# Pool work, weight turns, attention steps and mask order rearranged in the recurrent stages of a vision tower kernel

**Trace summary.** How to read it: one execution, slowest core, us unless ns; L and a number is a source line. 1 busy time by engine, 2 the same in 40 slices (tenths; PEclk the granted TensorE clock), 3 DMA queues, 4 the chain that set the end, 5 groups by cost and what they waited for, 6 DMA issues and landing times. The chain is left out here.

```text
span 688.3 us, 24929 instructions
## 1 busy us (share of the span) xinstructions
PE 576.5 (84%) x10766; PEld 502.1 (73%) x10766; DVE 485.2 (70%) x1409; ACT 395.9 (58%) x693; POOL 42.5 (6%) x49
## 2 busy tenths in 40 slices
PE   0886772863999999999999998689999998765996
PEld 0664551442999999999999866678988888763475
DVE  1324369776899988888888889566667765975566
ACT  1220377734878888888888621557776762652430
POOL 0000000004010000000000100031110110041000
PEclk9998976785899999999999999799999998985999
DMA  9800031030111111111111120200000000002000
GB/s 232 279 2 0 33 103 53 2 90 6 31 45 45 44 46 51 44 44 44 44 53 44 57 74 1 59 2 3 4 3 4 3 3 1 1 0 75 0 16 21
DMA packets 37292, 28.64 MB, mean 42 GB/s; under 512 B 3742, under 2 KB 34254, under 8 KB 37230
## 3 DMA queue, kind: packets, MB, share of 16 engines
q1 hardware_dynamic: 33508, 25.68, 12.7%
q10 hardware_dynamic: 3722, 2.10, 1.3%
HBM read 16.08 MB, written 1.96 MB: 26 GB/s over the span
## 5 line engine op out<-in xcount | busy, mean ns | idle before, releaser
L1177 PE MATMUL moe_ps<-moe_xm,expert_halves 128*128 128x74 f16 x3072 | 121.1, 201 | 10.9 <-DVE moe_xm L1332 10.8
L1177 PEld LDWEIGHTS moe_ps<-moe_xm,expert_halves 128*128 128x128 f16 x3072 | 114.1, 99 | 12.0 <-DVE moe_xm L1332 10.4
L1264 ACT ACTIVATE moe_gates<-moe_ps,expert_scale 128x1184 f32<-128x1184 f32 x64 | 79.9, 1248 | 17.2 <-PE moe_ps L1191 16.2
L1185 PE MATMUL moe_ps<-moe_state,expert_halves 128*128 128x74 f16 x1984 | 76.9, 196 | 0.0
L980 ACT COPY moe_ps<-expert_bias 128x1184 f32<-128x1184 f32 x64 | 73.4, 1148 | 2.1
L1185 PEld LDWEIGHTS moe_ps<-moe_state,expert_halves 128*128 128x128 f16 x1984 | 70.9, 97 | 0.0
L1341 DVE SCALAR_TENSOR_TENSOR moe_terms<-moe_gates 128x592 f32<-128x592 f32 x64 | 49.5, 773 | 6.6 <-ACT moe_gates L1264 2.1
L1191 PE MATMUL moe_ps<-moe_state,expert_halves 128*128 128x74 f16 x992 | 43.7, 196 | 0.0
L1350 DVE SCALAR_TENSOR_TENSOR moe_hf<-moe_gates 128x296 f32<-128x296 f32 x64 | 29.9, 467 | 14.5 <-ACT moe_gates L1272 14.5
L1650 PEld LDWEIGHTS thr_ps<-thr_h_hi,expert_halves 128*128 128x128 f16 x864 | 27.9, 96 | 15.3 <-DVE thr_h_hi L1917 15.2
L1650 PE MATMUL thr_ps<-thr_h_hi,expert_halves 128*128 128x32 f16 x864 | 32.9, 177 | 6.2 <-DVE thr_h_hi L1917 6.2
(11 more groups left out here) (384 smaller groups left out, 1322.3 us busy)
## 6 DMA issues: line engine op xcount, KB each, us to landing
hs<-moe_state SPq DMA_DIRECT2D x32, 148.0 KB, 2.2
moe_later<-moe_state SPq DMA_DIRECT2D x32, 148.0 KB, 2.2
front_region<-in_x_dram SPq DMA_DIRECT2D x6, 576.0 KB, 11.0
gates_f<-in_L_ffn_Wi_dram SPq DMA_DIRECT2D x1, 2048.0 KB, 19.0
gates_f<-in_L_ffn_Wh_dram SPq DMA_DIRECT2D x1, 2048.0 KB, 21.5
rel_pos_scores<-front_second SPq DMA_DIRECT2D x2, 528.0 KB, 3.0
front_second<-rel_pos_scores SPq DMA_DIRECT2D x8, 128.0 KB, 2.7
ffn_w<-in_L_ffn_w_dram ACTq DMA_DIRECT2D x2, 512.0 KB
```

Of the source, the lines that this page charges most:

```text
L1177: last = nc.tensor.matmul(dst, wgt[0][:, ex, q, :], rhs[k], start=False, stop=False, skip_group_check=True)
L1185: nc.tensor.matmul(dst, wgt[1][:, ex, q, :], state[:, 1 - s, 0, ex, :], start=False, stop=False, skip_group_check=True)
L1264: nc.scalar.activation(gates[:, g, :, 0:G, :].rearrange("p e q n -> p e (q n)"), ps[:, g * EG:(g + 1) * EG, 0:G * N], ACT.Tanh, scale=scal ...
```

**Old kernel.**

| | before |
|---|---|
| time, median of 3 | 691.24 us (691.07 to 691.61) |
| the profiled execution | 690.13 us, span 688.3 us |
| mean granted TensorE clock | 0.923 of full speed |
| busy: PE, DVE, ACT, POOL | 576.5, 485.2, 395.9, 42.5 us |
| routing block | about 146 to 169 us of the span |
| LSTM steps, then output products | 170 to 390, 390 to 435 us |
| start of the attention stage, first GRU tanh | 436.8, 444.88 us |
| step 0 and step 1 of the GRU, first VectorE operation | 446.14, 452.18 us |
| last GRU state, mixing, last stage's first operation | 571.78, 572.6 to 620.6, 622.03 us |

**Computes.**

```python
# L0_ffn: router, top 2 of 8 LSTM experts over the tokens of all images
logits = flat_x @ router_w + router_b
top_vals, top_idx = jax.lax.top_k(logits, K)
rw = jax.nn.softmax(top_vals, axis=1)
...
gates = xt @ Wi + h @ Wh + b                      # in every step
c = sigmoid(f_) * c + sigmoid(i_) * tanh(g_)
h = sigmoid(o_) * tanh(c)                         # output h @ Wo + bo
...
y = jnp.einsum('ken,nk,keno->no', mask, rw, out)

# L1_attn
x = x + gamaka_pe(T, D)[None]                     # positions
# GRU of four threads
r = sigmoid(xr + hr);  z = sigmoid(xz + hz);  n = tanh(xn + r * hn)
h = (1.0 - z) * n + z * h
...
scores = jnp.einsum('kbtd,kbsd->kbts', q, k) / sqrt(D)
attn = softmax(scores + mask[:, None], axis=-1)   # 0 <= t - s < cycle of the thread
attn_out = jnp.einsum('kbts,kbsd->kbtd', attn, v)
comb = jnp.concatenate([gru_out, attn_out], axis=-1)
beat = jnp.einsum('kij,kbtj->kbti', w_beat, comb)
thr = layer_norm(beat + x[None], norm_g[:, None, None, :], norm_b[:, None, None, :])
merged = jnp.moveaxis(thr, 0, 2).reshape(B, T, 4 * D)
out = jnp.einsum('ij,btj->bti', w_mix, merged)
return layer_norm(out + x, bn_g, bn_b)            # added to the residual by the caller
```

**Patch.**

- Routing block: the low half of the inputs (`x_lo`) is formed by VectorE, and Pool goes to the bias parts once the turned inputs (`xt`) are there.
- LSTM output block: VectorE masks parts 6 to 11 before it adds the rows of the second group; the bias tile is no longer filled with zeros by Pool, and the bias products read three rows of it where they read 128.
- GRU block: turns of the weights and of the second group of inputs come later, the local attention is shifted by one step, later input products go at other steps into another PSUM bank, the low half of the last inputs is formed at step 4.
- The constant shift (norm bias times mixing weights) was one row copied to all partitions and added to the inputs by Pool (`x1s`); it is now one row that a product with ones adds in the mixing. Pool's add of positions waits for less.
- Mixing block: the last bias is added to the residual during the GRU, Pool's part is on VectorE, ScalarE normalises the third group too, and a square-root table load is put at the end of ScalarE's GRU block.
- One clearing of semaphores, with its barrier, is left out ahead of the last stage.

```diff
         nc.gpsimd.tensor_copy(iota16[:], iota[:]).then_inc(S["iota16"], 1)
-        pool.wait_ge(S["x_hi"], 1)
-        nc.gpsimd.tensor_tensor(x_lo[:].rearrange("p (b s) -> p b s", s=TOK), by_image, x_hi[:].rearrange("p (b s) -> p b s", s=TOK), ALU.subtract).then_inc(S["x_lo"], 1)
+        pool.wait_ge(S["xt"], 3)
         pool.wait_ge(S["bo"], 32)
...
             nc.vector.tensor_copy(xt[:, at:at + wd], ps[:, n, 0:wd]).then_inc(S["xt"], 1)
+        v.wait_ge(S["x_hi"], 1)
+        nc.vector.tensor_tensor(x_lo[:].rearrange("p (b s) -> p b s", s=TOK), by_image, x_hi[:].rearrange("p (b s) -> p b s", s=TOK), ALU.subtract).then_inc(S["x_lo"], 1)
         v.wait_ge(S["lg"], 1)
...
         pool.wait_ge(s_gates[1], IMGS)
-        nc.gpsimd.memset(tw.ones, 1.0).then_inc(S["gru_pool"], 1)
-        nc.gpsimd.memset(tw.brow, 0.0).then_inc(S["gru_pool"], 1)
+        nc.gpsimd.memset(tw.ones[0:3, :], 1.0).then_inc(S["gru_pool"], 1)

...
                 recurrent_biases()
-            if m > KINDS and m % KINDS == 1:
-                rows(m // KINDS - 1)
-        rows(len(RANGES) - 1)
+            if m == KINDS + 1:
+                rows(0)
+        for r in range(1, len(RANGES)):
+            rows(r)

...
         sp.wait_ge(S["gru_parts"], 5)
-        sp.wait_ge(S["gru_pool"], 2)
+        sp.wait_ge(S["gru_pool"], 1)
         for k in range(3):
...
     CHUNK = 4
-    LATER = {0: 1, 1: 2, 3: 3, 4: 4, 7: 5, 10: 6, 13: 7, 16: 8, 19: 9}
+    LATER = {0: 1, 3: 2, 6: 3, 9: 4, 12: 5, 15: 6, 18: 7, 21: 8, 24: 9}
     with ExitStack() as ctx:
...
         x1 = st.sb("x1", [P, TILES, D])
-        x1s = st.sb("x1s", [P, TILES, D])
+        ones = st.sb("ones", [1, P])
+        shift_row = st.sb("shift_row", [1, D])
         ncols = st.sb("ncols", [P, 2 * K])
...
         ps = st.ps("ps")
-        names = ("const", "rows", "win", "bn", "pool", "v", "xt_tp", "xt", "m_mm", "m", "wtp", "wt", "ncols", "shift", "shift_mm", "shift_sb",
-     "xn", "x_hi", "x_lo", "xw", "xw_pad", "xn_mm", "xn_sb", "x1s", "table", "wm", "mask",
+        names = ("const", "rows", "win", "bn", "pool", "v", "xt_tp", "xt", "m_mm", "m", "wtp", "wt", "ncols", "shift_mm", "shift_sb",
+     "xn", "x_hi", "x_lo", "xw", "xw_pad", "xn_mm", "xn_sb", "x1", "gain", "table", "wm", "mask",
      "g_mm", "g", "v_mm", "v_sb", "th", "mn", "e", "rden", "p", "pt", "pt_sb", "ao", "ao_sb",
...
 nrows = sa.sb("nrows", [2 * K, P])
-shift = sa.sb("shift", [P, K, P])
-shift_row = sa.sb("shift_row", [P, D])
 win = sa.sb("win", [TW, K * TW])
...
         nc.gpsimd.memset(h_zero[:], 0.0).then_inc(S["pool"], 1)
+        nc.gpsimd.memset(ones[:], 1.0).then_inc(S["pool"], 1)
         nc.gpsimd.memset(xw[:, NTOK:WCOLS], 0.0).then_inc(S["xw_pad"], 1)
...
         pool.wait_ge(S["bn"], 48)
-        pool.wait_ge(S["x_lo"], 3)
-        nc.gpsimd.tensor_tensor(x1[:], x1[:], pos[:], ALU.add).then_inc(S["x1s"], 1)
-        pool.wait_ge(S["x1s"], 1)
-        pool.wait_ge(S["shift_sb"], 1)
-        nc.gpsimd.tensor_tensor(x1s[:], x1[:], shift_row[:].unsqueeze(1).to_broadcast([P, TILES, D]), ALU.add).then_inc(S["x1s"], 1)
+        pool.wait_ge(S["x_lo"], 2)
+        pool.wait_ge(S["xt"], 3)
+        nc.gpsimd.tensor_tensor(x1[:], x1[:], pos[:], ALU.add).then_inc(S["x1"], 1)
         for u in range(WINDOWS):
...
                 dst, w = bank_pair(bank, wd)[:, k, :, :], 3 * k + gate_no
-                nc.tensor.matmul(dst, tw.brow[:, w, :], tw.ones[:, 0:wd * B], start=(k == 0), stop=False, skip_group_check=True)
+                nc.tensor.matmul(dst, tw.brow[0:3, w, :], tw.ones[0:3, 0:wd * B], start=(k == 0), stop=False, skip_group_check=True)
                 for wgt, x in ((tw.wi_hi, x_hi), (tw.wi_lo, x_hi), (tw.wi_hi, x_lo)):
...
             for k in range(K):
-                last = nc.tensor.matmul(ps[:, N_BANK, k * B:(k + 1) * B], tw.brow[:, 3 * k + 2, :], tw.ones[:, 0:B], start=(k == 0), stop=False, skip_group_check=True)
+                last = nc.tensor.matmul(ps[:, N_BANK, k * B:(k + 1) * B], tw.brow[0:3, 3 * k + 2, :], tw.ones[0:3, 0:B], start=(k == 0), stop=False, skip_group_check=True)
             return last
...
                 dst = ps[:, bank, k * CHUNK * B:k * CHUNK * B + len(ts) * B]
-                nc.tensor.matmul(dst, tw.brow[:, 12 + k, :], tw.ones[:, 0:len(ts) * B], start=(k == 0), stop=False, skip_group_check=True)
+                nc.tensor.matmul(dst, tw.brow[0:3, 12 + k, :], tw.ones[0:3, 0:len(ts) * B], start=(k == 0), stop=False, skip_group_check=True)
                 for wgt, x in ((tw.wi_hi, x_hi), (tw.wi_lo, x_hi), (tw.wi_hi, x_lo)):
...
         def values(c):
-            pe.wait_ge(S["xn_sb"], 1 + sum(n < 3 * c + 2 for n in LATER))
+            pe.wait_ge(S["xn_sb"], 2)
             if c >= 1:
...
             pe.wait_ge(S["v_sb"], c + 1)
+            pe.wait_ge(S["xn_sb"], 1 + sum(n < 3 * c + 7 for n in LATER))
             for k in range(K):
...
         def shifts():
-            pe.wait_ge(S["shift"], 1)
+            pe.wait_ge(S["wt"], 6)
+            pe.wait_ge(S["xn_sb"], 3)
             for k in range(K):
-                last = nc.tensor.matmul(ps[:, T_BANK, 0:P], shift[:, k, :], wt[:, WM + k, :], start=(k == 0), stop=(k == K - 1))
+                last = nc.tensor.matmul(ps[0:1, T_BANK, 0:P], ncols[:, K + k:K + k + 1], wt[:, WM + k, :], start=(k == 0), stop=(k == K - 1))
             last.then_inc(S["shift_mm"], 1)
...
                 inputs_there(chunk_steps(LATER[n])[-1])
-                pe.wait_ge(S["xn_sb"], 1 + sum(i < n for i in LATER))
-                if n >= 3:
-                    pe.wait_ge(S["v_sb"], (n - 2) // 3 + 1)
+                if n == 0:
+                    pe.wait_ge(S["xt"], 2)
+                    new_input(V_BANK, LATER[n])
                 else:
-                    pe.wait_ge(S["xt"], 2)
-                new_input(V_BANK, LATER[n])
+                    if n == 3:
+                        pe.wait_ge(S["wt"], 6)
+                    elif n == 6:
+                        pe.wait_ge(S["shift_sb"], 1)
+                        pe.wait_ge(S["pt_sb"], 1)
+                    else:
+                        pe.wait_ge(S["pt_sb"], n // 3 - 1)
+                    new_input(T_BANK, LATER[n])

...
         last.then_inc(S["m_mm"], 1)
+
         def weights_turned(bank, at):
...
         inputs_turned(0)
-        weights_turned(1, WB)
-        weights_turned(3, WB + 4)
-        weights_turned(2, WM)
-        inputs_turned(1)
         inputs_there(1)
...
         new_bias().then_inc(s_n, 1)
-        pe.wait_ge(S["wt"], 6)
         inputs(1, 0).then_inc(s_z, 1)
...
         new_input(T_BANK, 0)
+        inputs_turned(1)
         inputs_turned(2)
...
                 new_bias()
-            c = n // 3
-            if n % 3 == 0:
-                if n == 0:
+            c, phase = (n - 1) // 3, (n - 1) % 3
+            if n == 0:
+                pe.wait_ge(S["xn_sb"], 1)
+                weights_turned(T_BANK, WB)
+            elif phase == 0:
+                if n == 1:
                     pe.wait_ge(S["xt"], 3)
                     pe.wait_ge(S["mask"], 2)
-                    pe.wait_ge(S["xn_sb"], 1)
-                if 2 <= c <= WINDOWS:
+                if 2 <= c:
                     attended(c - 2)
...
                     queries(c)
-            elif n % 3 == 1:
+                if n == 1:
+                    pe.wait_ge(S["wt"], 3)
+                    weights_turned(T_BANK, WB + 4)
+                if n == 4:
+                    shifts()
+            elif phase == 1:
                 if c < WINDOWS:
...
                     turned(c - 1)
+                if n == 2:
+                    pe.wait_ge(S["wt"], 5)
+                    weights_turned(T_BANK, WM)
             else:
...
                     values(c)
-                if n == 2:
-                    shifts()
-                if c == WINDOWS:
+                else:
                     attended(c - 1)
...

-        high(0)
-        for n, bank in enumerate((1, 3)):
+        def beat_weights(n):
             act.wait_ge(S["wtp"], 2 + n)
             for x in range(2):
-                nc.scalar.activation(wt[:, WB + 4 * n + x:WB + 4 * n + x + 3:2, :], ps[:, bank, :].rearrange("p (k x j) -> p k x j", k=2, x=2)[:, :, x, :],
+                nc.scalar.activation(wt[:, WB + 4 * n + x:WB + 4 * n + x + 3:2, :], ps[:, T_BANK, :].rearrange("p (k x j) -> p k x j", k=2, x=2)[:, :, x, :],
                                      ACT.Copy, scale=(0.5, 1.0)[x]).then_inc(S["wt"], 1)
-        act.wait_ge(S["wtp"], 4)
-        nc.scalar.copy(wt[:, WM:WM + K, :].rearrange("p k j -> p (k j)"), ps[:, 2, :]).then_inc(S["wt"], 1)
+
+        def mix_weights():
+            act.wait_ge(S["wtp"], 4)
+            nc.scalar.copy(wt[:, WM:WM + K, :].rearrange("p k j -> p (k j)"), ps[:, T_BANK, :]).then_inc(S["wt"], 1)
+
+        high(0)
         high(1)
...
             nc.scalar.activation(tn[:], npre[:], ACT.Tanh, scale=scale[:, 3:4]).then_inc(s_tn, 1)
-            c = n // 3
-            if n % 3 == 0:
```

(78 more changed lines are left out.)

**Estimate beforehand.** The kernel was taken as barrier-separated stages, each edit priced by what ends last in its stage. Terms -4.0-3.0+0+1.5-1.9+0.3-0.8=-7.9 took 691.24 to 683.3 us; predicted 683.5, between 680.0 and 687.5.

**Effect.** Change in run time: +5.6%.

The changed kernel takes 728.1 us (726.0 to 734.2, 4 runs) where the kernel before takes 691.15: a ratio of 1.056, 95% interval 1.053 to 1.060. It is 37 us slower; 683.5 was forecast.

A forecast was written before the change was run, and what follows sets the result against it.

The forecast's parts named there:

- three-row bias products stream the same columns and bring nothing: GRU loop in the attention stage: bias products over three rows stream unchanged columns, so no gain or cost was counted.
- The strongest contrary way named: Routing contention between Pool and VectorE, 0.2 us in each of 37 steps, start and table load: 693 us; slower 0.03.
- The routing block, -4.0 forecast: Routing stage: x_lo's subtraction leaves Pool, bias operations start earlier, VectorE ends the stage; about -4.0 us.
- start 9 us earlier: Routing stage: without the x_lo subtraction, Pool's six bias operations can start some 9 us earlier.
- what ends the block: Routing stage: VectorE would end it, with x_lo mostly in the idle time before its logits.
- The LSTM output block, -3.0 forecast: LSTM output stage: masks first removes TensorE's 2.38 us wait, and two small waits go; -3.0 us.
- The attention stage, about 0 forecast: Step 0 about 1.3 us later, Pool's 2.9 us position add inside it, other add gone -2.6; loop nets about 0.
- their term of 1 us: Attention stage: weight turns in steps 0 to 2 give about 1 us back.
- The table load, +1.5 forecast: Attention stage: the 1.28 us load, formerly hidden behind the barrier, stands ahead of it with the last attended copy; +1.5 us.
- The mixing, -2.4 forecast with the barrier: Mix tail -1.9 us (no Pool stretch, ScalarE takes rows, one add early), shift product +0.3, dropped semaphore clearing -0.8.
- The barrier's part: Dropped semaphore clearing: -0.8 us of a 1.39 us gap.
- 0.3 was forecast for all: Mixing: the product that adds the constant shift costs +0.3 us.

**Why the prediction was wrong.**

**The step that failed: "three-row bias products stream the same columns and bring nothing".** These are TensorE's products that add the GRU biases: three rows of bias parts times ones. The columns are the same as with 128 rows, and nothing was put into the sum for them. But in the kernel each stands between products over 128 rows, and in these traces each change from an operand of 3 or 64 rows to one of 128, or back, adds about 0.1 us: the starts of neighbours lie 0.13 us apart instead of 0.03. A set of four bias and twelve input products took 1.30 us instead of 0.57. The loop has 36 such sets (26 us), nine sets of later inputs at 0.7 us more each (6.5 us), and the bias of every next step at about 0.1 us (3.6 us): 36 us by this estimate, where the loop with three rows took 157.9 us and with 128 rows 119.6. TensorE had almost no idle time left in the loop before (35.18 of 36 us busy from 484 to 520), so nearly all of it was paid: in 32 of the 36 steps the granted clock was 0.96 or more both with three rows and with 128, and these steps were 31.1 us longer with three rows, 0.97 each. That makes 35 us for 36 steps, as an estimate.

This is the main cause of the measured outcome: with the bias products alone put back to 128 rows the kernel took 684.1 us instead of 728.1, and with three rows alone put into the kernel before it took 735.1 instead of 690.6. It is the changes of size and not the small products: the same three-row products put four in a row took 699.8 us. With 64 rows it was 728.8, with 96 rows 690.1. Of these, 735.1, 699.8, 728.8 and 690.1 are of one run each.

**Not all of the difference is shown to be theirs.** The two profiled executions, with three rows and with 128, differ by 45.2 us. Besides the 35 us above, about 2 us are the changes of size ahead of the loop: from the stage's start to the first GRU operation of VectorE, the way to the first step, it was 14.8 us, and 12.8 with the small products side by side at the same granted clock of 0.50. Most of the rest goes with a lower granted clock in the kernel with three rows: some 3 us in the other four steps of the loop, whose granted clock was 0.50 to 0.72, nearly 3 on the way to the first step, and 3.2 in the mixing, whose instructions are the same (clock 0.89 against 0.96). Whether the three rows brought the clock down is open: with 96 rows, and no cost of size changes, it was low at the start as well and the mixing took 48.7 us.

The Trainium skill, page "TensorEngine Tiling (Array Packing)", section "Key Properties", says that changing the tiling mode drains TensorE; its section "Available Configurations" has row tiles of 32, 64 and 128 rows. The traces agree with both: starts 0.13 us apart at each change between 64 and 128 rows, and 0.03, as without a change, between 96 and 128. That the small operand was treated as such a tile is what the timings suggest; no record names the mode.

**The strongest contrary way named was the wrong one.** It priced contention in the routing block and reordered PSUM waits at 0.2 us a step, for 693 us. Neither showed: with the bias over 128 rows the routing block gained 3.9 us and the 36 steps 4.5. In the changed kernel the steps grew by 0.94 us each, through TensorE's own queue.

**The routing block, -4.0 forecast, came by another way.** The first LSTM operation started at 167.0 us instead of 169.9, with the block itself starting 0.9 us later; with 128 bias rows and no such delay it started at 166.0, so the block gained 3.8 to 3.9. But two steps to it failed. Pool's bias operations could not start 9 us earlier: they began at 160.13 us instead of 161.93, after 9.6 us that the profile books as "issue", and took 3.4 us instead of 4.5. And VectorE didn't become what ends the block: the next block began 3.5 us after Pool's last cast before (166.45 to 169.94) and after (163.56 to 167.04), so the transfer of the bias parts still ended it. The gain is that of Pool's chain, which took 7.6 us from its first operation to its last cast before and 3.4 after. What held Pool until 160 us is open. It was not its inputs: in the kernel before, the operand of its subtraction was complete at 154.65 us and it began at 158.90, and in all eight kernels traced it sat idle for 9.1 to 9.8 us after its cast of the index row, whichever operation came next. VectorE's own subtraction took 2.16 us, and the logits behind it came 0.7 us later than before, reckoned from the start of the block.

**The LSTM output block, -3.0 forecast, held.** From the first LSTM operation to the attention stage it was 263.3 us instead of 266.9. The last masks ended at 422 us and TensorE no longer waited 2.38 us for them.

**The attention stage, about 0 forecast, missed even without the three rows.** The position add of Pool did fall into step 0 and stretched a VectorE operation of 0.29 us to 2.92. With 128 rows the way to the first step was 0.7 us longer (1.3 forecast), at a granted clock of 0.84 against 0.71, and the 36 steps took 119.6 us instead of 124.1, a gain of 4.5 where about 1.3 was forecast. Of it 2.9 us lie in the first four steps, 2.3 of them in the step that lost Pool's other add, so the weight turns cost less there than their term of 1 us. Another 2.0 lie in the next fourteen, where every third step, 3.83 us with a later input set before, took 3.40: the sum had no term for moving these sets. No run takes these parts one by one. With three rows the way to the first step was 5.5 us longer: TensorE came out of 3.59 us of idle time at the barrier in both kernels, but the granted clock was 0.51 from 429 to 445 us, nearly all at the lower level (1.2 GHz), where with 128 rows it was 0.89. With 96 rows it was 0.61 and the way 12.3 us, so the drag of the three rows is not shown to be what held it down.

**The table load, +1.5 forecast, held:** the way from the last step to the mixing was 1.4 us longer (2.2 with 128 rows).

**The mixing, -2.4 forecast with the barrier, missed.** It was 0.7 us shorter with 128 bias rows (granted clock 0.96, where the kernel before had 0.87) and 2.6 longer in the changed kernel (0.89). The barrier's part is there (1.39 to 0.53 us), and no VectorE operation is stretched by Pool any more. But the product that adds the shift reads one row between products over 128: at full clock it took 0.61 us of a tile's 1.51 (with 128 rows 0.23 of 1.12), and there are ten tiles, so TensorE had 6 us more work in the block; 0.3 was forecast for all. With 128 bias rows VectorE waited 4.6 us for the mixing products, and 2.1 before. It is the same mis-pricing as that of the bias; with this row padded to 128 as well the block took 0.6 us less.

**The last stage, not in the sum, grew by 1.2 us.** ScalarE issues four weight transfers ahead of its square root, and the third took 2.08 us to issue instead of 0.50, so VectorE waited 1.17 us for the root instead of 0.35. With 128 bias rows the stage grew by 2.3 us, 1.0 of it in this wait.

Without the three-row term the total stood: 683.5 was forecast, and 684.1 us is what the change gives with the bias over 128 rows. That it came so close is in part luck: the attention stage brought 3.7 us that were not forecast, and the mixing, the table load and the last stage together came out 4.7 us worse than their terms.

**What to carry to other kernels.**

Count the changes of contraction rows in the order of TensorE's instructions. Here a product over few rows between products over 128 cost about 0.2 us more, some seven times the 0.03 us by which such products follow each other. Where TensorE has no idle time left, pad it with zeros to 96 or 128 rows, or, as the second best (699.8 us against 684.1), put all small products of a group side by side. Read the starts of neighbours in TensorE's timeline, since durations hid it (0.20 against 0.19 us).

**What the runs showed of the hardware that was not expected.**

- A bfloat16 product of 64 columns over 3 or 64 rows is as long as one over 96 or 128 by its record (0.20 against 0.19 us), but its start and that of its 128-row successor each come 0.1 us later, at full clock. At the lower clock (0.50) a change cost about as much: from an input product to the next bias product it was 0.18 us with three rows and 0.05 with 96.
- In the GRU loop 96 and 128 rows mix freely; 64 and 128 do not.
- The stop looks like work: from 484 to 520 us TensorE is booked as busy for 36.00 us both with three rows and with 128, but 585 products fall into it with three rows and 791 with 128.
- A float32 product of 128 columns over one row cost 0.61 us of a tile's time between products over 128 rows, and 0.23 over 128 rows.
